# A new queue order on five engines and in PSUM, constant root biases, one table set for tanh and exp, and additions, squarings and small steps on other engines

**Profile.** How to read it: one execution, slowest core, us unless ns; L and a number is a source line. 1 busy time by engine, 2 the same in 40 slices (tenths; PEclk the granted TensorE clock), 3 DMA queues, 4 the chain that set the end, 5 groups by cost and what they waited for, 6 DMA issues and landing times. The chain is left out here.

```text
span 348.7 us, 5886 instructions; the slowest of 8 cores (343.0 to 348.7 us)
## 1 busy us (share of the span) xinstructions
PE 246.9 (71%) x2186; PEld 185.6 (53%) x2186; DVE 251.8 (72%) x486; ACT 229.6 (66%) x319; POOL 163.7 (47%) x184
## 2 busy tenths in 40 slices
PE   0016526576867999973499779799964586999795
PEld 0005314364444677841267666576743465888684
DVE  1798866996778787769778577998796659945310
ACT  0059982463033834187867589999699999999722
POOL 0858503738034653338925465796527136741000
PEclk9999955988896999998599999999988889999999
DMA  6995693035300540623300070440000080000000
GB/s 162 312 306 208 146 225 114 1 123 121 99 24 4 119 124 0 189 56 91 93 2 1 3 221 24 131 111 2 0 3 1 20 236 2 3 15 2 2 15 15
DMA packets 33920, 28.96 MB, mean 83 GB/s; under 512 B 1476, under 2 KB 31588, under 8 KB 33252
## 3 DMA queue, kind: packets, MB, share of 16 engines
q1 hardware_dynamic: 33892, 28.59, 29.4%
HBM read 19.61 MB, written 8.91 MB: 82 GB/s over the span
## 5 line engine op out<-in xcount | busy, mean ns | idle before, releaser
L1285 POOL TENSOR_TENSOR zs<-zc,zs 128x1024 f32<-128x1024 f32 x19 | 44.7, 2368 | 22.4 <-ACT zc L1602 22.4
L664 DVE TENSOR_REDUCE zmin<-zc 128x4 f32<-128x1024 f32 (+1 forms) x24 | 28.7, 1212 | 0.4
L1601 ACT ACTIVATE zs<-zc,below 128x1024 f32<-128x1024 f32 x24 | 27.3, 1138 | 0.5 <-DVE zmin L664 0.4
L1602 ACT ACTIVATE zc<-zc,above 128x1024 f32<-128x1024 f32 x24 | 27.2, 1135 | 0.0
L1290 POOL TENSOR_TENSOR zs<-zs 128x1024 f32<-128x1024 f32 x9 | 17.0, 1893 | 20.3 <-ACT zs L1626 20.3
L1960 PE MATMUL pu<-pack_early,zs 128*128 128x128 f32 x136 | 21.7, 284 | 5.2 <-DVE zc L654 1.5
L679 DVE TENSOR_REDUCE nmax<-pu 128x4 f32<-128x768 f32 (+1 forms) x18 | 18.5, 1041 | 9.3 <-PE pu L1882 9.2
L1626 ACT ACTIVATE zs<-zs 128x1024 f32<-128x1024 f32 x24 | 24.9, 1048 | 0.3
L2163 PE MATMUL pu<-hid,h1t 128*128 128x256 f32 x96 | 22.9, 384 | 1.6 <-DVE zc L654 1.6
L2163 PE MATMUL pav<-hid,h2t 128*128 128x256 f32 x96 | 22.5, 383 | 0.0
L1960 PEld LDWEIGHTS pu<-pack_early,zs 128*128 128x128 f32 x136 | 16.0, 146 | 8.7 <-POOL zs L1290 3.4
(11 more groups left out here) (319 smaller groups left out, 763.1 us busy)
## 6 DMA issues: line engine op xcount, KB each, us to landing
scr<-parts SPq DMA_DIRECT2D x16, 192.0 KB, 2.5
scr<-parts SPq DMA_DIRECT2D x8, 384.0 KB, 3.1
zc<-in_x_all SPq DMA_DIRECT2D x2, 1024.0 KB, 12.8
zs<-in_x_all SPq DMA_DIRECT2D x2, 1024.0 KB, 16.8
scr<-parts SPq DMA_DIRECT2D x16, 128.0 KB, 2.9
q_st<-scr SPq DMA_DIRECT2D x8, 256.0 KB, 4.8
k_st<-scr SPq DMA_DIRECT2D x8, 256.0 KB, 5.8
q_st<-scr SPq DMA_DIRECT2D x4, 512.0 KB, 4.5
```

The costliest lines, as they stand in the source:

```text
L664: last = V.tensor_reduce(out=zmin[:, h:h + heads], in_=zc[:, n * UNIT:(n + 1) * UNIT].rearrange("p (h k) -> p h k", k=width), axis=AX_X, o ...
L1285: G.tensor_tensor(zs[:, c], zc[:, c], zs[:, c], ALU.add).then_inc(sum_done[n], 1)
L1601: S.activation(low, z, ACT.Sqrt, bias=below[:], scale=0.5)
L1602: return S.activation(high, z, ACT.Sqrt, bias=above[:], scale=0.5)
```

**Old kernel.**

| | us |
|---|---|
| median of 3 runs | 352.22 (349.73 to 352.77) |
| the profiled execution's own time | 350.41 |
| its span on the slowest core (5) | 348.7 |
| spans of the 8 cores | 343.0 to 348.7 |
| busy PE / DVE / ACT / POOL | 246.9 / 251.8 / 229.6 / 163.7 |

**Computes.**

```python
# layer 0, feed-forward: one maximum over all sequences
xn = (x - mu) * rsqrt(var + LN_EPS) * ln_gamma + ln_beta
gamma = max(abs(xn))
xq = clip(xn * QB / gamma, -QB + EPS, QB - EPS)
y = einsum('bsd,du->bsu', xq, w_q) * (gamma * beta / QB)

# layer 0, attention (16 heads of 8, window 128)
scores = einsum('bhnqd,bhnkd->bhnqk', qb, kb) * scale
attn = softmax(where(allowed, scores, NEG))

# layer 1, attention
tq, sq = expmap0_split(q); tk, sk = expmap0_split(k)   # cosh and sinh
neg_inner = einsum('bhie,bhje->bhij', tq, tk) - einsum('bhid,bhjd->bhij', sq, sk)
dist = arccosh(maximum(neg_inner, 1.0 + 1e-07))
attn = softmax(causal(-dist ** 2 / sqrt(D))) * spike_mask
y = einsum('bhij,bhjd->bhid', attn, v) @ W_out + b_out

# layer 1, feed-forward
h = silu(tlin(x, w1, s1)) * tlin(x, w2, s2)            # then gelu(h1), gelu(h2), w3
```

**Patch.** It rewrites the order of the calls in the queues of SyncE, VectorE, GpSimd, ScalarE and TensorE and the order in which PSUM buffers are held, and with the order it changes five things.

- The two bias tiles of the square roots are gone; the biases are constants of the instruction.
- `tanh` runs in the table set `exp_and_others`, which also has exp. The list now has 20 changes of the table set where it had 22.
- `sum_cosh`: 8 more of the 24 additions are on VectorE (13 instead of 5), 8 fewer on GpSimd (11 instead of 19).
- `square_log`: ScalarE has 4 instead of 3, VectorE 12 as before (others of them), GpSimd 8 instead of 9.
- Small steps change engine: in the first part `normed(1)`, `normed(3)`, `normed_again(0)`, `normed_again(2)`, `latent_scaled(1)` and `split(0, 2)` go from VectorE to GpSimd, `latent_scaled(2)` the other way; later `split(1, 0)` goes to VectorE and `split(1, 2)` to GpSimd.

The first chunk of the whole input is loaded ahead of the core's own sequences, and its moments and normalisation come ahead of the own sequences' steps in the queues. No function is new.

```diff
--- before.py
+++ after.py
@@ -62,36 +62,35 @@
 
 BANK_USES = {
     "unit0": [
-        (0, "z"), (1, "z"), (0, "max0"), (0, "max3"), (0, "max5"), (0, "exp1"), (0, "exp3"), (1, "max1"), (1, "max3"), (1, "exp4"), (1, "exp3"),
-        (0, "f1_2"), (0, "f2"), (2, "max3"), (1, "f1_0"), (2, "exp5"), (2, "exp0"), (2, "exp4"), (0, "min3"), (0, "min4"), (3, "max0"), (3, "max4"),
-        (0, "sub0"), (0, "sub2"), (0, "sub3"), (0, "sub5"), (2, "f1_2"), (3, "exp5"), (3, "exp4"), (1, "min1"), (1, "min4"), (1, "min5"), (2, "min0"),
-        (2, "min1"), (1, "sub2"), (2, "min5"), (2, "min4"), (1, "sub3"), (1, "sub5"), (1, "av1"), (3, "min0"), (2, "sub3"), (2, "sub4"), (3, "min3"),
-        (2, "sub5"), (2, "av1"), (3, "sub0"), (3, "sub1"), (3, "sub5"),
+        (2, "z"), (4, "z"), (0, "max1"), (0, "max2"), (0, "exp1"), (0, "exp3"), (1, "max4"), (1, "exp5"), (1, "exp2"), (1, "exp3"), (0, "f1_2"),
+        (2, "max0"), (2, "max1"), (2, "max4"), (2, "max5"), (0, "min0"), (2, "exp1"), (2, "exp2"), (0, "min4"), (3, "max4"), (3, "max2"), (0, "sub2"),
+        (0, "sub5"), (3, "exp5"), (1, "min0"), (3, "exp4"), (1, "min4"), (3, "av0"), (2, "min0"), (2, "min2"), (2, "min1"), (1, "sub2"), (2, "min5"),
+        (2, "min4"), (1, "sub5"), (2, "sub1"), (2, "sub3"), (2, "sub4"), (3, "min2"), (2, "sub5"), (2, "av1"), (3, "sub0"), (3, "sub1"), (3, "sub5"),
+        (3, "av1"),
     ],
     "unit1": [
-        (2, "z"), (5, "z"), (0, "max4"), (7, "z"), (0, "exp0"), (0, "exp4"), (1, "max4"), (1, "exp5"), (1, "exp2"), (0, "f1_0"), (2, "max0"),
...
@@ -222,7 +221,6 @@
         w1t, w2t, w3t = *pick("w1t", "w2t"), by("w3t", HC)
         h1t, h2t = sb("h1t", [P, HC, HID]), sb("h2t", [P, HC, HID])
         mhalf, zero = sb("mhalf", [P, 2 * PRE]), sb("zero", [P, 1])
-        below, above = sb("below", [P, 1]), sb("above", [P, 1])
 
 
 
@@ -453,47 +451,47 @@
                 use("yffn", s).wait_drained(sp)
                 sp.dma_start(out_seq[s], x[:, s]).then_inc(out_done.sem, 16)
 
+            load_chunk(0)
+            load("early")
             load_x()
-            load_chunk(0)
             load("first")
-            load("early")
             load_chunk(1)
             load_chunk(2)
+            load_chunk(3)
+            load_deep(1)
+            load("rest")
             load_ternary()
-            load("first_bf")
-            load("rest")
-            load_chunk(3)
-            shift_ones()
-            load_deep(1)
             load("near")
             write_parts(0, 0)
             load_scales()
...
@@ -508,8 +506,6 @@
 
             def constants():
                 V.memset(mhalf[:], -0.5)
-                V.memset(below[:], (MIN_COSH - 1.0) / 2)
-                V.memset(above[:], (MIN_COSH + 1.0) / 2)
                 V.memset(zero[:], 0.0).then_inc(consts_set, 1)
 
             def moments0():
@@ -928,72 +924,66 @@
                 u.wait_full(dve)
                 V.tensor_tensor(x[:, s], u.ap[:, 0:T].rearrange("p (k d) -> p k d", k=BLK), x[:, s], ALU.add).then_inc(u.free, 1)
 
+            chunk_moments(0)
             constants()
             moments0()
-            chunk_moments(0)
             value_weights()
+            latent_gates()
             normed(0)
-            normed_again(0)
-            latent_gates()
             chunk_moments(1)
-            normed(1)
+            half_most(0)
+            chunk_moments(2)
             pool_tokens(0)
-            chunk_moments(2)
             chunk_moments(3)
+            half_normed(3)
+            ternary_magnitudes()
+            latent_projections(0)
+            half_normed(5)
...
+            attention_out(0)
+            attended(3, 0)
+            output(0)
             attended(3, 1)
-            attention_out(0)
-            heads_reduced(1, 5)
-            clamp_cosh(2, 0)
-            clamp_cosh(2, 2)
+            sum_cosh(1, 3)
             gate_logits(3)
+            sum_cosh(1, 4)
             gated_norm(3)
             mix(3)
-            output(0)
+            sum_cosh(1, 2)
+            clamp_cosh(2, 0)
+            clamp_cosh(2, 3)
+            layer0_out(3)
+            clamp_cosh(2, 2)
+            shift_lo("mT1", 1, 1)
+            moments1(3)
             clamp_cosh(2, 1)
-            shift_lo("mT1", 1, 1)
-            clamp_cosh(2, 3)
-            heads_reduced(2, 0)
-            square_log(1, 1)
-            heads_reduced(2, 1)
-            layer0_out(3)
-            moments1(3)
             normed1(3)
             importance(3)
+            heads_reduced(2, 0)
+            heads_reduced(2, 1)
             heads_reduced(2, 2)
             heads_reduced(2, 3)
+            spikes(3)
+            projected1(3, 0)
+            projected1(3, 1)
             clamp_cosh(2, 5)
-            spikes(3)
-            square_log(1, 4)
+            gate_values(3, "f1_0")
+            minkowski(3)
             clamp_cosh(2, 4)
-            projected1(3, 1)
             heads_reduced(2, 4)
-            projected1(3, 0)
...
@@ -1321,37 +1320,40 @@
                 pool.wait_ge(zsr_ready.sem, zsr_ready.at(s))
                 G.tensor_tensor(zsr[:], zsq[:], zsr[:], ALU.add).then_inc(zsum_ready.sem, 1)
 
-            power0()
-            power_again()
             clear_values()
             clear_keys()
             chunk_scales(0)
+            power0()
+            power_again()
+            normed_again(0)
+            chunk_scales(1)
+            normed(1)
+            split(0, 0)
+            chunk_scales(2)
+            normed(2)
             normed_again(1)
-            chunk_scales(1)
-            chunk_scales(2)
-            split(0, 0)
             chunk_scales(3)
             deep_weights(0)
+            split(0, 1)
             residual0(0)
-            normed(2)
             residual0(1)
-            split(0, 1)
+            normed_again(2)
             latent_scaled(0)
             window(0, 5)
-            clip_input(0)
+            normed(3)
             window(0, 1)
             window(0, 0)
             window(0, 2)
-            normed_again(3)
-            clip_input(1)
             window(0, 4)
             window(0, 3)
-            split(0, 3)
-            clip_input(2)
+            normed_again(3)
...
+            window(2, 3)
             sum_cosh(0, 0)
-            window(2, 3)
             sum_cosh(0, 1)
-            sum_cosh(0, 2)
             sum_cosh(0, 3)
             sum_minima(0)
-            square_log(0, 0)
-            square_log(0, 1)
-            square_log(0, 2)
+            sum_cosh(0, 4)
+            sinh_series(1)
+            square_log(0, 3)
             power1(2)
             importance_products(2)
-            sum_cosh(0, 5)
-            square_log(0, 5)
-            residual1(2)
             sinh_series(2)
             window(3, 5)
-            clip_input(3)
+            values1(1)
+            split(1, 2)
             window(3, 1)
             window(3, 0)
             window(3, 2)
             window(3, 4)
             window(3, 3)
+            sum_cosh(1, 1)
             sum_cosh(1, 0)
-            sum_cosh(1, 1)
-            residual0(3)
-            sum_cosh(1, 2)
-            sum_cosh(1, 3)
             sum_minima(1)
-            square_log(1, 0)
-            sum_cosh(1, 4)
+            square_log(1, 1)
             sum_cosh(1, 5)
             power1(3)
             importance_products(3)
             square_log(1, 5)
-            residual1(3)
-            values1(1)
-            sum_cosh(2, 0)
-            sum_cosh(2, 1)
+            square_log(1, 4)
+            square_log(1, 3)
             sinh_series(3)
             sum_minima(2)
             sum_cosh(2, 4)
-            square_log(2, 3)
-            sum_cosh(2, 5)
+            square_log(2, 4)
             square_log(2, 5)
+            residual1(2)
             sum_cosh(3, 0)
+            values1(2)
+            sum_cosh(3, 2)
+            residual1(3)
+            sum_minima(3)
             sum_cosh(3, 1)
-            sum_cosh(3, 2)
-            sum_minima(3)
-            values1(2)
-            sum_cosh(3, 3)
-            square_log(3, 0)
+            square_log(3, 5)
             values1(3)
 
         @block.scalar
         def _(act):
             S = nc.scalar
             own = Chain(act, act_own)
...
             def half_normed(n):
                 c, k = HALVES[n]
@@ -1598,8 +1593,8 @@
 
             def roots(high, low, z):
 
-                S.activation(low, z, ACT.Sqrt, bias=below[:], scale=0.5)
-                return S.activation(high, z, ACT.Sqrt, bias=above[:], scale=0.5)
+                S.activation(low, z, ACT.Sqrt, bias=(MIN_COSH - 1.0) / 2, scale=0.5)
+                return S.activation(high, z, ACT.Sqrt, bias=(MIN_COSH + 1.0) / 2, scale=0.5)
 
             def root(s, n):
                 c = slice(n * UNIT, (n + 1) * UNIT)
@@ -1647,76 +1642,75 @@
                     act.sem_inc(exp1_done.sem, 1)
 
             act.wait_ge(consts_set, 1)
-            transposes0(0)
             half_normed(0)
             clear_queries()
+            half_scaled(0)
```

(204 more changed lines are left out.)

357 lines of the change are left out of this document (175 added, 182 removed), and 26 rows, old and new, of the table BANK_USES.

**After the run.** The kernel now needs 7.8% less time.

The kernel after takes 324.4 us (median of four runs, 323.5 to 331.1) against 352.1 us beside it on the same chip: a ratio of 0.922, 95% interval 0.916 to 0.928, so 27.6 us less. Its profiled execution has a span of 323.4 us on the slowest core, 316.4 to 323.4 us on all eight.

What follows compares the result with a forecast made beforehand. It took ScalarE, fullest from 180 to 320 us, and its idle start as the stages that matter: 352.2 - 3 (start) - 1.5 (ScalarE's work) - 1.5 (additions) = 346.2 us; predicted 346 us, range 338 to 355.

Steps and rivals of the forecast that it cites:

- The start: First 35 us: first chunk of the whole input normalised first, ScalarE begins some 6 us earlier, 3 us kept.
- the third of 21.3 us: Start: ScalarE's idle time of 21.3 us until the first own sequence is transposed; a third, some 6 us, estimated as gained.
- the half that is kept: Start: 3 us of the 6 kept, as own normalised input comes behind two weight preparations on VectorE.
- the round trip through DRAM: Behind the start: with VectorE, the DRAM round trip of queries and keys was said still to bound what follows.
- The stage that bounds: 180 to 320 us: ScalarE is the fullest engine, 127.3 of 140 us busy, 12.7 us open.
- ScalarE's work: ScalarE stage, 180 to 320 us: two table loads of 1.28 us go, one square of about 1.0 us comes; 1.5 us less.
- The additions: Between root and log: eight additions go from GpSimd to VectorE, latency 0.94 us less each; 1.5 us of 12.7 us closed.
- The way to a slower time: 180 to 280 us: VectorE takes 11.4 us more, delaying the last sequence's embedding and split; about 357 us; slower by over 1% 0.20.

**Why the prediction was wrong.**

The kernel was forecast at 346 us and took 324.4 us. The direction was right and the size was off by a factor of more than four. With the parts put in one after the other the time goes down like this:

| kernel | us | step |
|---|---|---|
| before | 352 | |
| new prologue only | 343 to 344 | -8.6 |
| new order throughout, additions on the old engines, old tables and biases | 339 (one run) | about -4 |
| and 8 more additions on VectorE | 327.5 | -11 to -12 |
| and shorter work on ScalarE (constants, 20 table loads) | 324.4 | -3 to -4 |

**The main cause** is the order of the queues together with the additions that moved to VectorE. With the prologue of before put back, the kernel after took 334.6 us (ratio 0.949), so 18 us are gained behind the prologue. With only the additions put back on GpSimd the kernel after lost about 11 us (ratio 0.953 instead of 0.922; 9 to 12 us in its two runs). The same additions moved in the old order made the kernel 5.6 us slower (ratio 1.016). Neither the order nor the additions give the 18 us alone. Both experiments with the additions put them by hand at near places of queues that were made for another split of them: in the new order five of sequence 1 stood in a row ahead of the sum of the minima, in the old order two stood ahead of the first clamp of sequence 2. How much of the loss is due to these places, in the one order and in the other, stays open.

**The start.** The forecast was that ScalarE would begin 6 us earlier and that 3 us of this would be kept. ScalarE did begin 6.8 us earlier (14.5 instead of 21.3 us), and with only the start reordered the kernel was 3.6 us faster (0.8 to 6.4 us by the interval). That term was right, in part by luck, since neither the third of 21.3 us nor the half that is kept was worked out from anything. The prologue as a whole gave 8.6 us (ratio 0.976). The step that was missed lies further on. In the queue of VectorE before, the maximum of the fourth half stood behind two window maxima, which wait for queries and keys to come back through DRAM. VectorE's timeline before, and ScalarE's behind it:

```profile
56.69 1.23 DVE L679 TENSOR_REDUCE nmax<-pu 128x8 f32<-128x1024 f32 x1 [3.29 <-PE pu L1882]
57.84 1.21 DVE L679 TENSOR_REDUCE nmax<-pav 128x8 f32<-128x1024 f32 x1
58.97 1.21 DVE L591 TENSOR_REDUCE zs<-hid 128x1 f32<-128x1024 f32 x1
...
60.21 1.21 ACT L1453 ACTIVATE hid<-pu,pack_early 128x1024 f32<-128x1024 f32 x1 [6.76 <-DVE zs L591]
```

ScalarE stood 6.76 us, until 60.2 us, for the buffer that this maximum frees. After, the fifth maximum comes ahead of the first window maximum:

```profile
46.79 1.20 DVE L587 TENSOR_REDUCE zs<-hid 128x1 f32<-128x1024 f32 x1
...
48.46 2.35 DVE L675 TENSOR_REDUCE nmax<-pu 128x8 f32<-128x1024 f32 x2
```

The old order could be read in the queue of VectorE. The forecast said that the round trip through DRAM bounded what follows, and did not ask what else was queued behind it. No run moved this maximum alone, so its share of the 5 us that the prologue gives beyond the start is argued from the traces.

**The stage that bounds.** The forecast took 180 to 320 us, where ScalarE had 127 of 140 us of work, as the stage that matters, and counted nothing between the start and 180 us. That step failed. In the traces, from the last log of sequence 0 to the end it took 147.7 us before and 142.4 us after, 5 us less. Another 9 us came from the stage ahead of that, 139 to 201 us before, where no engine was busy for more than 76% of the time. Nearly all of that lies between the first root and the last log of sequence 0. Span, busy time of TensorE, its weight loads, VectorE, ScalarE and GpSimd, granted clock and DMA, in the kernel before and in the one with only the new prologue:

```profile
162.70:201.20 38.50, 28.81 (x274) 20.85 (x275) 28.87 (x49) 28.61 (x43) 22.37 (x18) 0.83 0.17 39
153.20:192.20 39.00, 29.07 (x274) 21.03 (x275) 28.81 (x49) 28.57 (x42) 22.72 (x19) 0.82 0.17 40
```

In the kernel after, and in the kernel after with the additions put back on GpSimd:

```profile
150.90:181.40 30.50, 24.51 (x245) 18.85 (x246) 27.47 (x42) 26.40 (x40) 19.80 (x21) 0.89 0.13 26
150.30:181.00 30.70, 24.08 (x242) 18.27 (x243) 25.52 (x42) 26.26 (x39) 21.52 (x22) 0.88 0.13 26
```

The 8 us here belong to the new order, with the squares and small steps that changed engine in it: the new prologue does not give them, and the additions on GpSimd do not take them away. With the old biases and table loads put back in the kernel after, the last log of sequence 0 ends at 181.4 us too. ScalarE was idle for 9.9 us before and for 4.1 us after, and a wait of TensorE of 5.8 us for keys on their way back from DRAM is gone. A stage in which every engine is partly idle had more to give to an order than the full one. That ScalarE was full was no proof that it set the end either: with constant biases alone its work fell by 4.7 us and the time by nothing (ratio 0.9985, 0.994 to 1.003).

**ScalarE's work.** The forecast counted two table loads less and one square more, 1.5 us. It gave the constant biases no price. The traces have it: 1138 ns for a root of 128 x 1024 with a tile as bias and 1044 ns with a constant, for 48 roots 48 x 0.094 = 4.5 us. The Trainium skill, on the page ScalarE: Activation LUTs, section What ACT_TABLE_LOAD costs, states about 93 ns more for each operand that is a pointer to a [128,1] tile; the trace agrees with its 94 ns. With tiles and tables both put back in the kernel after, 7.4 us of work cost some 4 us of time; in the old order the constants alone gave nothing. The term was too small by more than half.

**The additions.** The forecast took 2.37 us on GpSimd against 1.43 us on VectorE, a latency shorter by 0.94 us, and counted 1.5 us. In the new order the move was worth about 11 us. The step that failed is that only the addition's own latency was counted. While GpSimd adds, it also holds up instructions of VectorE. With the additions back on GpSimd a VectorE addition of 128 x 32 elements took 3.74 us instead of 0.19 us, ending 0.3 us after GpSimd's 11.66 us of additions. The kernel before has the same in its own trace, where a square that takes 1.22 us alone took 3.37 us. Its timeline, GpSimd, then VectorE:

```profile
240.62 4.70 POOL L1285 TENSOR_TENSOR zs<-zc,zs 128x1024 f32<-128x1024 f32 x2
...
241.90 1.21 DVE L664 TENSOR_REDUCE zmin<-zc 128x8 f32<-128x1024 f32 x1
243.03 3.37 DVE L886 TENSOR_TENSOR zs<-zs 128x1024 f32<-128x1024 f32 x1
```

The minimum over one tile ran at its full speed beside GpSimd's additions. The square, whose two inputs are the same SBUF tile, ended at 246.4 us, 1.1 us after they did at 245.3 us, so it hardly ran until then. The mean of VectorE's squares, 1492 ns (1218 ns after), was a sign of this on the page of before: one could have asked why an addition took 1.43 us and a square 1.49 us on the same engine where a pass of the same size took 1.22 us. The Trainium skill, on the page SBUF — State Buffer, section Who interferes with whom, states that a VectorE instruction with two SBUF inputs contends with a GpSimd instruction that reads SBUF and that the later one blocks; the traces agree, the minimum with one input going on undisturbed. In one place they show more: the addition of 128 x 32 elements began at 217.3 us, and it stood also through the fifth of GpSimd's additions, which by their mean of 2.33 us began only at 218.4 us.

How much of VectorE's time goes this way can be added up in the traces. Take each VectorE instruction that took over 0.15 us longer than the fastest of its shape and tiles in any run; if its own length is taken off its end, it stood until within 0.5 us of the end of a GpSimd instruction, in every case. The excess, on the slowest core, was 17.8 us before and 8.6 us after. Of this, behind the first 139 us before and 128 us after, it was 8.3 us before, 5.0 us after, and 13.3 us with the additions put back on GpSimd. These 8.3 us more are about the 7.9 us by which that kernel's span was longer. In the old order the same move of the additions took it only from 8.3 to 5.7 us, while VectorE's busy time rose from 251.8 to 259.2 us. That is the nearest that the traces come to a reason why the move pays in one order and not in the other. That each of these stops reached the end was not shown: the additions on GpSimd are also 1.1 us longer each, and in a row of five they push back the sum of the minima, which ended at 221.0 us instead of 216.0 us, and what hangs on it.

**The way to a slower time.** The forecast named VectorE, with 40 of 50 us of work, as what the additions could overfill, at about 357 us (half of 11.4 us on 352.2 us is 358). In the old order the time came out like that, 358.4 us with the additions alone, but the traces do not show the way that was named, so that the nearness of the number is luck. VectorE was no fuller: in the stage that grew from 49 to 56 us it worked 46.9 of 56 us, after 42.3 of 49 us. ScalarE was idle there for 9.8 us instead of 2.6 us, so what the additions held back was single results that it waited for. The new order avoids that: from 181 to 229 us VectorE works 42.5 of 48 us and ScalarE is idle for 3.5 us. The range of 338 to 355 us had no room for parts that only pay together.

**What to carry to other kernels.**

When a change rewrites the order of static queues, busy shares bound little: look for stages in which no engine is full, and in each queue for a ready step behind one that waits for a round trip. Compare the mean of an instruction on VectorE with the fastest of the same shape; where it is longer, look at what GpSimd does at that moment, and price a move between the two engines by the instructions that it holds up or frees, not by its own latency. Parts of such a change are not to be priced one by one in the old order: here one part was worth about 11 us in the new order and cost 5.6 us in the old.

**What the runs showed of the hardware.**

In these traces VectorE's instructions with two SBUF inputs can stand still behind GpSimd's additions for whole instructions, and a small one can be hit hardest: 0.19 us became 3.74 us. It is not only two inputs: with the additions back on GpSimd a tensor-scalar of 128 x 64 elements with one SBUF input took 2.24 us instead of 0.20 us and ended with GpSimd's additions, while a minimum over 128 x 1024 elements took its 1.21 us beside them. The roots on ScalarE take 1044 ns with a constant bias and 1138 ns with a 128x1 tile. A table load takes 1.28 us in every place (23 in the trace before, 21 after), and in both traces the next activation that is ready starts right behind it.
